# Attended values of a half in one batch of eight groups, with three banks for units and two for score tiles

## The edit

Both batches of a half become one of 64 matmuls, behind step 2 of the next half, into one whole bank (256 columns for each of two groups of four heads), and VectorE adds both chunks at once. To hold a half's probabilities until then there are 20 slots of one unit (before: 6 slots of two). The bank that the third score tile had goes to a third bank for units, so score tiles now go round two. The stacked keys lie in three buffers of half the size (before: two that held two halves each), and the order of heads in the steps, the order in which the keys are stacked and the steps in which VectorE copies keys and splits the context are moved by one or two. At the end the inverse sums go through one transfer less, and the up weights are loaded later.

```diff
-SLOTS = 6
+SLOTS = 20
+KEPT = 3
...
-        probs = sb("probs", [P, SLOTS, 2, BK], F32)
+        probs = sb("probs", [P, SLOTS, BK], F32)
         k_stack_at = place[0]
-        k_stack = [sb(f"k_stack{i}", [P, H, BK], F32R) for i in range(2)]
+        k_stack = [sb(f"k_stack{i}", [P, HP, BK], F32R) for i in range(KEPT)]
         assert place[0] <= nc.sbuf_usable_end, (place[0], nc.sbuf_usable_end)
...
-        tile_banks = [ps_tile[:, 0, :], ps_tile[:, 1, :], ps_out[:, 1, :]]
+        tile_banks = [ps_tile[:, 0, :], ps_tile[:, 1, :]]
+        unit_banks = [ps_unit[:, 0, :], ps_unit[:, 1, :], ps_out[:, 1, :]]
+        def unit_bank(h, s):
+            return unit_banks[(STEPS * (h - 3) + s) % 3]
...
-        def stacked_count(r, m, back):
-            return 3 * HG // 2 * 16 * (m + (r - back) // 4 + 1)
+        def stacked_count(n):
...
+        def pair_of(s):
+            jp, a = s // 8, s % 8 // 4
+            return jp, a
+        def tile_head(s):
+            jp, a = pair_of(s)
+            return HG * a + 2 * jp + s % 4 // QT, s % QT
+        def tile_column(s):
+            head, t = tile_head(s)
+            return head * QT + t
+        def unit_slot(n, jp, a, kt):
+            return (STEPS * n + 8 * jp + 4 * a + kt) % SLOTS
...
-                if r % 2 == 1 and in_range(h, 3, HALVES - 3):
-                    nxt = 2 * m + r // 2 + 1
-                    sync.wait_ge(v_projected, KT * (nxt - 1))
-                    sync.dma_start(ctx_raw[nxt % 2][:], ctx[nxt]).then_inc(ctx_landed[nxt % 2], 16)
...
-                    need(sync, unit_scored, STEPS * (h - 3))
-                    sync.wait_ge(k_hi_made, 2 * h + 2)
-                    def stack_keys(row, part, j):
-                        sync.dma_start(
-                            k_stack[r // 2][DH * row:DH * (row + 1), HP * eta + j:HP * (eta + 1):HG, :]
-                            .bitcast(F32), part[DH * j:DH * (j + 1), :, :].bitcast(F32)
-                        ).then_inc(k_stacked[j // 2][r], 16)
-                    for late in ((0, 1), (2, 3)) if h == 0 else (range(HG),):
+                    for late in range(2):
+                        need(sync, unit_scored, STEPS * (h - 3) + 8 * (late + 1) if h >= KEPT else 0)
+                        sync.wait_ge(k_hi_made, 2 * h + 2)
                         for row, part in ((0, k_hi), (1, k_hi), (2, k_lo)):
-                            if row == 2 and late[0] == 0:
+                            if row == 2 and late == 0:
                                 sync.wait_ge(k_lo_made, 2 * h + 2)
-                            for j in late:
-                                stack_keys(row, part, j)
+                            for j in (2 * late, 2 * late + 1):
+                                sync.dma_start(
+                                    k_stack[h % KEPT][DH * row:DH * (row + 1), j:HP:HG, :].bitcast(F32),
+                                    part[DH * j:DH * (j + 1), :, :].bitcast(F32)
+                                ).then_inc(k_stacked[late][h % KEPT], 16)
                 if h == 0:
                     sync.wait_ge(w_lo_made, 2)
                     sync.wait_ge(q_projected, 1)
                     load_ones(1)
+                    load_ones(2)
+                if r % 2 == 0 and in_range(h, 2, HALVES - 4):
...
                 if h == 0:
                     sync.wait_ge(w_lo_made, 2)
                     sync.wait_ge(q_projected, 1)
                     load_ones(1)
+                    load_ones(2)
+                if r % 2 == 0 and in_range(h, 2, HALVES - 4):
+                    nxt = h // 2 + 1
+                    sync.wait_ge(v_projected, KT * (nxt - 1))
+                    sync.dma_start(ctx_raw[nxt % 2][:], ctx[nxt]).then_inc(ctx_landed[nxt % 2], 16)
                 if in_range(h, 2, HALVES + 1):
...
-            load_integers(1, up_q)
+            sync.wait_ge(sums_inverted, 1)
+            for b in range(4):
...
-            sync.wait_ge(sums_inverted, 1)
-            sync.dma_start(turned_dram[:, 0:32], stats_t[:, 0:32]).then_inc(turned_stored, 16)
-            sync.wait_ge(turned_stored, 16 * (HALVES + 1))
-            sync.dma_start(
-                inverse_dram[:], bass.AP(tensor=turned_dram.tensor, offset=0,
-                                         ap=[[96, 2 * STEPS], [96 * 32, 4], [1, 32]]),
-            ).then_inc(inverse_stored, 16)
-            sync.wait_ge(inverse_stored, 16)
+            sync.wait_ge(inverse_stored, 16 * 4)
             sync.wait_ge(out_scaled, 2 * HALVES)
             for chunk in range(C):
                 spread_row(inverse_dram, chunk, inverse_landed)
-            for i in range(4):
+            sync.wait_ge(unit_scored, STEPS * HALVES)
+            load_integers(1, up_q)
+            for n in range(HALVES - KEPT, HALVES):
...
-                        pair = (STEPS // 2) * (h - 3) + s // 2
                         act.wait_ge(unit_scored, unit + 1)
-                        need(act, pair_used, pair - SLOTS + 1)
-                        nc.scalar.activation(probs[:, pair % SLOTS, s % 2, :], ps_unit[:, s % 2, :],
+                        old = unit - SLOTS
+                        if old >= 0:
+                            act.wait_ge(pair_used, 8 * (old // STEPS) + old % 8 + 1)
+                        nc.scalar.activation(probs[:, unit % SLOTS, :], unit_bank(h, s),
                                              ACT.Exp).then_inc(unit_exped, 1)
...
-                        nc.scalar.activation(tile_banks[tile % 3], tile_banks[tile % 3], ACT.Exp,
-                                             bias=block_neg_max[:, eta, s:s + 1],
-                                             accum_out=block_sum[:, eta, s:s + 1]).then_inc(tile_summed, 1)
+                        nc.scalar.activation(tile_banks[tile % 2], tile_banks[tile % 2], ACT.Exp,
+                                             bias=block_neg_max[:, eta, tile_column(s):tile_column(s) + 1],
+                                             accum_out=block_sum[:, eta, tile_column(s):tile_column(s) + 1]
+                                             ).then_inc(tile_summed, 1)
...
-            def add_out(group, chunk):
-                dve.wait_ge(pair_used, KT * (group + 1))
-                dve.wait_ge(out_scaled, group + 1)
-                nc.vector.tensor_tensor(o_acc[:, chunk, :], o_acc[:, chunk, :],
-                                        ps_out[:, 0, 0:T], ALU.add).then_inc(out_added, 1)
+            def add_out(half_done):
+                chunks = slice(2 * (half_done % 2), 2 * (half_done % 2) + 2)
+                dve.wait_ge(pair_used, 2 * KT * (half_done + 1))
+                dve.wait_ge(out_scaled, 2 * (half_done + 1))
+                nc.vector.tensor_tensor(o_acc[:, chunks, :].rearrange("p c t -> p (c t)"),
+                                        o_acc[:, chunks, :].rearrange("p c t -> p (c t)"),
...
-                        nc.vector.tensor_reduce(block_neg_max[:, (r - 1) % 2, s:s + 1], tile_banks[tile % 3],
+                        nc.vector.tensor_reduce(block_neg_max[:, (r - 1) % 2, tile_column(s):tile_column(s) + 1],
+                                                tile_banks[tile % 2],
                                                 AX.X, ALU.max, negate=True).then_inc(tile_maxed, 1)
-                    if s in (4, 8) and in_range(h, 1, HALVES - 1):
+                    if s in (5, 9) and in_range(h, 1, HALVES - 1):
                         k_high(h, r, m, s // 4 - 1)
-                    if s in (5, 9) and in_range(h, 1, HALVES - 1):
+                    if s in (6, 10) and in_range(h, 1, HALVES - 1):
                         k_low(h, s // 4 - 1)
...
-                    if s == 4 and in_range(h, 4, LAST + 1):
-                        add_out(2 * (h - 4) + 1, 2 * (r % 2) + 1)
+                    if s == 4 and in_range(h, 4, LAST):
+                        add_out(h - 4)
...
-                    if s == 12 and in_range(h, 3, LAST):
-                        add_out(2 * (h - 3), 2 * ((r - 1) % 2))
                     if r in (1, 2) and s >= 14 - r and weight_round(m):
                         weight_step(m, 3 * (r - 1) + s - 14 + r)
-                    if r % 2 == 1 and s in (6, 7, 10, 11) and in_range(h, 1, HALVES - 3):
-                        split_high(2 * m + r // 2 + 1, (r // 2 + 1) % 2, (6, 7, 10, 11).index(s))
+                    if r % 2 == 1 and s in (7, 8, 11, 13) and in_range(h, 1, HALVES - 3):
+                        split_high(2 * m + r // 2 + 1, (r // 2 + 1) % 2, (7, 8, 11, 13).index(s))
...
-            add_out(2 * HALVES - 1, C - 1)
+            add_out(HALVES - 1)
...
-                        back = (r - 1) % 4
-                        if s % STEPS in (0, 2 * QT):
-                            pe.wait_ge(k_stacked[s // (2 * QT)][back], stacked_count(r, m, 1))
+                        if s % 8 == 0:
+                            pe.wait_ge(k_stacked[s // 8][(h - 1) % KEPT], stacked_count(h - 1))
                             if isinstance(h, int) and h == 1:
```

(148 more changed lines are left out.)

## The program it belongs to

```python
def _L0_xattn_ref(query, kv_source, w_q, w_k, w_v, w_o):
    q = (query @ w_q.T).reshape(B, T_q, N_HEADS, HEAD_DIM)
    k = (kv_source @ w_k.T).reshape(B, T_kv, N_HEADS, HEAD_DIM)
    v = (kv_source @ w_v.T).reshape(B, T_kv, N_HEADS, HEAD_DIM)
    scale = HEAD_DIM ** (-0.5)
    attn = jax.nn.softmax(jnp.einsum('bqhd,bkhd->bhqk', q, k) * scale, axis=-1)
    out = jnp.einsum('bhqk,bkhd->bqhd', attn, v).reshape(B, T_q, D_MODEL)
    return out @ w_o.T
...
x = x + _L0_xattn_ref(_layernorm(x, axis=-1), ctx_1024, L0_xattn_w_q, L0_xattn_w_k, L0_xattn_w_v, L0_xattn_w_o)
x = x + _L0_attn_ref(_layernorm(x, axis=-1), L0_attn_Wq_down, ...)
x = x + _L0_ffn_ref(_layernorm(x, axis=-1), L0_ffn_clip_x, L0_ffn_clip_down, ...)
```

## Where the time went without the edit

| what | value |
|---|---|
| time, median of 3 runs (lowest to highest) | 2477.83 us (2477.23 to 2480.61) |
| the profiled execution: own time, span | 2475.43 us, 2473.6 us |
| PE busy, share of the span | 2414.1 us, 98% |
| PEld busy | 1844.4 us, 75% |
| DVE busy | 1811.3 us, 73% |
| ACT busy | 1952.6 us, 79% |
| POOL busy | 399.1 us, 16% |
| mean granted clock of TensorE | 0.989 |
| one half, from a batch to the same batch of the next (chain, 1222.72 to 1245.56) | 22.84 us |
| exponent of a unit, of a score tile, the read of its sum (ACT, mean of one) | 599 ns, 665 ns, 205 ns |
| one step of ACT where it never waits (starts of two unit exponents, 1226.47 and 1227.63) | 1.16 us |
| maximum of a score tile (DVE, mean of one) | 685 ns |
| PE waiting for transfers of stacked keys in all (page, two groups) | 9.7 us + 3.3 us |

### Profiler output for the unedited kernel

The page is one execution under the profiler, slowest core; times in us unless marked ns, Lnnn a source line. Parts: engine busy times, 40 slices in busy tenths (PEclk is TensorE's granted clock), DMA queues, the critical chain, the costliest instruction groups (busy, mean ns, idle before and its releaser), DMA issues.

```text
span 2473.6 us, 48368 instructions
## 1 busy us (share of the span) xinstructions
PE 2414.1 (98%) x16506; PEld 1844.4 (75%) x16506; DVE 1811.3 (73%) x3819; ACT 1952.6 (79%) x4952; POOL 399.1 (16%) x401
## 2 busy tenths in 40 slices
PE   7999999999999999999999999999999999999897
PEld 5777777777777777777777777777777777776664
DVE  5787787777777777777777777777777777776455
ACT  4788888888888888888888888888888888888233
POOL 1121121121121121111111211211211211210000
PEclk9999999999999999999999999999999999999998
DMA  6543543443443444444444444434434434433500
GB/s 174 131 105 97 131 108 99 125 111 101 121 116 98 118 116 104 111 116 108 112 112 114 110 108 120 111 101 129 108 99 125 109 99 124 108 93 91 225 5 9
DMA packets 180890, 272.13 MB, mean 110 GB/s; under 512 B 61156, under 2 KB 94436, under 8 KB 173220
## 3 DMA queue, kind: packets, MB, share of 16 engines
q1 hardware_dynamic: 175748, 264.58, 40.6%
q10 hardware_dynamic: 4896, 4.46, 0.6%
HBM read 104.84 MB, written 9.06 MB: 46 GB/s over the span
## 4 chain that ended last, share of the span: by engine, by line
PE 84%; DVE 5%; SPq 4%; DMA 3%; issue 2%; ACT 1%; POOL 0%; POOLq 0%; DVEq 0%; ACTq 0%
PE ps_proj L1108 20%; PE ps_proj L1140 18%; PE ps_out L1221 13%; PE ps_unit L1194 13%; PE ps_tile L1179 10%; PE ps_out L1179 5%; SPq L471 4%; DMA k_stack<-k_lo 2%; DVE block_neg_max L851 1%; DVE k_hi L811 1%; DVE ctx_hi L724 1%; PE ps_proj L1272 1%; PE ps_out L1321 1%; PE ps_tile L1272 1%; DMA ctx_raw<-in_ctx 1%
## 5 line engine op out<-in xcount | busy, mean ns | idle before, releaser
L642 ACT ACTIVATE probs<-ps_unit 128x512 f32<-128x512 f32 x1568 | 937.5, 599 | 326.0 <-PE ps_unit L1194 324.4
L851 DVE TENSOR_REDUCE block_neg_max<-ps_tile 128x1 f32<-128x512 f32 x1046 | 714.8, 685 | 361.0 <-PE ps_tile L1179 348.0
L651 ACT ACTIVATE ps_tile<-ps_tile,block_neg_max 128x512 f32<-128x512 f32 x1046 | 696.0, 665 | 38.4 <-DVE block_neg_max L851 33.1
L1194 PEld LDWEIGHTS ps_unit<-q_stack,k_stack 98*128 98x128 f32 x3136 | 593.6, 191 | 135.9 <-ACT probs L642 7.0
L1194 PE MATMUL ps_unit<-q_stack,k_stack 98*128 98x256 f32 x3136 | 635.2, 284 | 3.6 <-ACT probs L642 3.6
L851 DVE TENSOR_REDUCE block_neg_max<-ps_out 128x1 f32<-128x512 f32 x522 | 357.3, 685 | 176.3 <-PE ps_out L1179 170.0
L1179 PE MATMUL ps_tile<-k_stack,q_stack 96*128 96x512 f32 x1046 | 432.1, 413 | 12.3 <-DMA k_stack<-k_lo 9.7
L1221 PE MATMUL ps_out<-probs,v_sb 128*32 128x256 f32 x6272 | 381.2, 384 | 0.8 <-ACT probs L642 0.8
L577 POOL TENSOR_TENSOR o_acc<-o_acc,alpha_cols 128x256 f32<-128x256 f32 x196 | 139.9, 734 | 1374.0 <-DMA alpha_cols<-rows 1374.0
L651 ACT ACTIVATE ps_out<-ps_out,block_neg_max 128x512 f32<-128x512 f32 x522 | 347.2, 665 | 15.7 <-DVE block_neg_max L851 13.0
L560 POOL TENSOR_TENSOR ctx_lo<-ctx_raw,ctx_hi 128x512 fp32r<-128x512 f32 x196 | 253.2, 1293 | 520.7 <-DVE ctx_hi L724 506.7
(11 more groups left out here) (189 smaller groups left out, 2271.4 us busy)
## 6 DMA issues: line engine op xcount, KB each, us to landing
k_stack<-k_hi SPq DMA_DIRECT2D x784, 128.0 KB, 2.4
ctx_raw<-in_ctx SPq DMA_DIRECT2D x49, 1024.0 KB, 6.5
k_stack<-k_lo SPq DMA_DIRECT2D x392, 128.0 KB, 2.4
alpha_cols<-rows SPq DMA_DIRECT2D x196, 128.0 KB
weight_raw<-in_w_gate_up SPq DMA_DIRECT2D x22, 256.0 KB, 4.4
turned_stats<-stats_t SPq DMA_DIRECT2D x98, 48.0 KB, 1.5
q_stack<-turned_stats SPq DMA_DIRECT2D x196, 8.0 KB, 2.0
integer_weights<-weight_int ACTq DMA_DIRECT2D x22, 128.0 KB, 6.3
```

Source lines behind the costliest of these rows:

```text
L642: nc.scalar.activation(probs[:, pair % SLOTS, s % 2, :], ps_unit[:, s % 2, :], ACT.Exp).then_inc(unit_exped, 1)
L651: nc.scalar.activation(tile_banks[tile % 3], tile_banks[tile % 3], ACT.Exp, bias=block_neg_max[:, eta, s:s + 1], accum_out=block_sum[:, et ...
L851: nc.vector.tensor_reduce(block_neg_max[:, (r - 1) % 2, s:s + 1], tile_banks[tile % 3], AX.X, ALU.max, negate=True).then_inc(tile_maxed, 1)
L1194: last = nc.tensor.matmul(ps_unit[:, s % 2, T * j:T * (j + 1)], k_stack[back // 2][0:ROWS + 2, head, P * kt:P * (kt + 1)], q_stack[0:ROWS ...
```

## Expected

The prediction took TensorE, busy 98%, to bound the stage of the halves. It set 50 to 80 us of loss and about 2 us at the end against 30 to 40 us gained: about 25 us slower, 2500 us, range 2446 to 2545 us.

## On the chip

Change in run time: +2.7%.

| | before | after |
|---|---|---|
| time, median (lowest to highest) | 2479.22 us (2477.23 to 2482.89) | 2546.78 us (2543.41 to 2548.66) |
| ratio, 95% interval | | 1.027 (1.0258 to 1.0282) |
| span of the profiled execution | 2473.6 us | 2545.3 us |
| PE busy, PEld busy | 98%, 75% | 97%, 72% |
| DVE busy, ACT busy | 73%, 79% | 71%, 77% |

The change costs 67.6 us. The sum of the work is nearly the same, and the mean granted clock is 0.99 in both. A half is 0.79 us longer, and there are 98 of them, which makes 77 us. In the profiled executions the last score tile starts 77.8 us later (2349.7 us against 2271.9 us), and the rest after it is 6.1 us shorter (195.6 us against 201.7 us). Their spans differ by 71.7 us and not by 67.6 us, since the profiled execution of the kernel before, at 2475.4 us, was faster than any of its runs in the table.

What follows compares the result with a forecast made beforehand.

Steps and rivals of the forecast that it cites:

- The gain of the merged batch: On TensorE, one batch boundary fewer per half: 0.19 us of refill and perhaps 0.1 us more, 19 to 29 us in all.
- The loss through two banks: Score tiles waiting on TensorE for banks: 0.6 us a half, 0.5 us more with splits; 50 to 80 us in all.
- The context splits: A 1.13 us split on VectorE delays a bank's release to 3.02 us, costing another 0.5 us in halves with splits.
- Catching up between batches: A second batch mid-half lets VectorE catch up; without it, VectorE must squeeze its work between batches. No separate size given.
- Earlier key stacking: Stacking keys earlier may take away waits for transfers, some 10 us of gain.
- The end of the kernel: The end has no second batch to overlap, a loss of about 2 us.
- The direction: The whole kernel becomes slower by over 0.2%, with a chance of 0.58.

## Looking back

### Why the prediction was right in its direction and too small in its size

**The main cause of the measured outcome** is that score tiles go round two banks where they went round three. A half has 16 steps with one score tile each, and a tile's bank is free again once VectorE has taken its maximum and ScalarE its exponent and sum. With three banks given back to score tiles, two left to units (the transposed scores, which had three), and nothing else changed, the changed kernel took 2482.8 us instead of 2546.8 us, 64 of the 67.6 us. What the two banks do: a tile's bank is free 1.95 us after its matmul starts, and the tile two steps later wants it after 1.88 us where the step between has only one projection matmul. It is late by 0.07 us and costs 0.28 us, and something like this happens in three steps of every half. With the twelve matmuls of a projection dealt out evenly, still on two banks, the kernel took 2487.9 us, and the same edit did nothing (2480.7 against 2482.2 us) to the kernel before with its three banks.

**The gain of the merged batch: right.** The prediction took 0.19 us of refill and perhaps 0.1 us more for a half, 19 to 29 us in all. The trace shows 0.32 us a half, 31 us. With three banks for score tiles and VectorE's key copies one step earlier, where they were before, the kernel with the merged batch took 2440.0 us, 42 us less than before; the prediction had put some 36 us for it, 10 us of them by way of the stacked keys. The idle time ahead of score tiles until stacked keys landed also went from 34.7 to 13.1 us beside it (both count TensorE's weight loads as well as its matmuls, so it and the 31 us do not simply add up).

**The loss through two banks: the mechanism right, its size too small. This is the step that failed.** The prediction said that short steps, those with one projection matmul, leave about 1.9 us where a bank needs 1.94 us. It put these waits at 0.2 us for each four steps and 0.6 us a half, and 0.5 us more in halves with context splits. Its terms add up to 0.85 us in the mean of a half; it wrote 0.5 to 0.8 us, 50 to 80 us in all. Measured were 1.20 us a half, 118 us: 0.28 us at step 8, 0.34 us at step 12, 0.36 us at step 0 and 0.22 us at step 9. The three short steps cost 0.98 us where 0.6 us had been put. The 0.2 us for a wait came from no row; the prediction's own 1.94 and 1.9 us make the bank 0.04 us late. What turns so little into 0.28 us is that the wait stands ahead of the tile's weight load. Loads that needn't wait start 0.23 us ahead of their matmul, and that of the waiting tile started 0.11 us after the bank was free. It is the same refill that the prediction had counted as the gain of the merged batch, 0.19 us for one boundary, and it came back three times a half. Not every wait costs it: at step 5 of every half the load started 0.12 us ahead of its matmul, and nothing was lost. The Trainium skill, in "TensorE: Matmul & The Clock Gate", section "Step-by-step: what each phase is for", says that TensorE loads the next tile's weights while a matmul runs and keeps the matmuls themselves in program order. The trace agrees for tiles that need not wait, with those 0.23 us.

The loss at step 9 was in no term of the prediction. It comes where three small additions of row sums stand ahead of a tile's maximum on VectorE, and it grows where they take more than their usual 0.17 us each.

**The context splits: about right.** The prediction gave them 0.5 us in every second half, 0.25 us in the mean of all. With the splits cut to 32 columns the changed kernel took 2529.6 us, 17 us less, and a half was 0.21 us shorter in the trace.

**Catching up between batches: wrong.** The prediction also said that a second batch in the middle lets VectorE catch up. With two banks for score tiles and both batches kept the kernel took 2584.5 us, and its score tiles lost 1.17 us a half, about as much as with the merged batch. So the missing second batch isn't what makes the loss.

**Earlier key stacking: wrong.** The prediction counted some 10 us of gain. Keys are stacked in an order that suits the first tiles better, but VectorE's copies of them come a step later, and the batch that gave the transfers 1.86 us more ahead of step 0 is gone. In the changed kernel this hardly shows (16.8 us of idle time ahead of score tiles, 34.7 us before), since TensorE is late anyway. With three banks it shows: 49.7 us in 74 waits. There the copies put back by one step took 43 us away, some of it through the projection's banks, which the same copies free. So the change had two faults, and mending the first alone made it look as if merging the batch gave nothing.

**The end of the kernel,** put at 2 us of loss: from the start of the last score tile to the end of the span it took 201.7 us before and 195.6 us after, 6.1 us less. The change also takes one transfer out there and loads a matrix later, and which of these did it isn't shown.

The direction, which had a chance of 0.58, came out by the mechanism that was forecast for it.

### What to carry to other kernels

Before a ring of buffers is made shorter, compare the time in which one comes free with the shortest stretch in which the ring goes round, not with the mean: here 1.95 us against 2.34 us in the mean and 1.88 us at the shortest. On TensorE, count that stretch to the weight load and not to the matmul: here a bank had to be free some 0.15 us before its matmul was due, and 0.07 us after it cost 0.28 us. Then look whether the same work dealt out evenly removes the waits. When a batch of work is moved away from a place, look at what used its time there, such as a transfer, and when mending one cause uncovers a second, change the second alone once more before judging the idea.

### What the runs showed of the hardware

A wait of a matmul can cost TensorE more than its length, since it holds up the weight load ahead of it. Where the bank was free 0.17 us before the matmul was due, the load started 0.12 us ahead of it and nothing was lost. Where it was free 0.05 us before, 0.09 us were lost, and 0.07 us late became 0.28 us. In that last case the load started 0.11 us after the release, in others 0.05 us after it.

A batch of 32 matmuls of 128x32 weights and 256 columns took 1.86 us and one of 64 took 3.59 us, 0.13 us less than two. The rest of what merging gives, 0.19 us, lies outside the batch, in the one tile that no longer follows it with 0.43 instead of 0.24 us.

DMA issues of 128 KB on SyncE mostly took 0.59 to 0.63 us each, one behind the other. Six of them until the last had landed took 6.6 us in the case shown (1235.04 to 1241.65), between five and six steps of this kernel.

Additions of 128x16 elements on VectorE took 0.17 us, and up to 0.7 us where GpSimd was at work beside them.
